# The reciprocal of the softmax sums, moved from VectorE to GpSimd as a power of minus one

**Trace summary.** How to read it: one execution, slowest core, us unless ns; L and a number is a source line. 1 busy time by engine, 2 the same in 40 slices (tenths; PEclk the granted TensorE clock), 3 DMA queues, 4 the chain that set the end, 5 groups by cost and what they waited for, 6 DMA issues and landing times. The chain is left out here.

```text
span 2937.4 us, 43030 instructions
## 1 busy us (share of the span) xinstructions
PE 2450.5 (83%) x15138; PEld 1244.2 (42%) x15138; DVE 1727.2 (59%) x2203; ACT 1096.9 (37%) x1819; POOL 412.2 (14%) x348
## 2 busy tenths in 40 slices
PE   6987977766668878996888699999777768899999
PEld 3654334324443334443666433334353354333333
DVE  4976168547963395555999444444464385644444
ACT  4764453204552432335677322222523413311111
POOL 1530010013420000001555100000001102300000
PEclk8998989897997988987999799999877967999999
DMA  4000000164310000000000000000100000000000
GB/s 170 1 2 4 0 1 0 43 188 107 100 38 0 0 0 0 0 0 1 3 2 2 2 0 0 0 0 0 49 0 0 0 0 6 0 7 4 7 4 7
DMA packets 17059, 55.25 MB, mean 19 GB/s; under 512 B 2504, under 2 KB 2504, under 8 KB 16248
## 3 DMA queue, kind: packets, MB, share of 16 engines
q1 hardware_dynamic: 16936, 53.52, 5.9%
HBM read 34.63 MB, written 18.87 MB: 18 GB/s over the span
## 5 line engine op out<-in xcount | busy, mean ns | idle before, releaser
L825 PE MATMUL banks<-h_normed,weights_experts 128*128 (+1 forms) x512 | 263.5, 596 | 5.2 <-PEq L55 5.2
L828 PE MATMUL banks<-h_normed,weights_experts 128*128 (+1 forms) x512 | 262.8, 595 | 0.0
L892 DVE TENSOR_TENSOR l3f_multiplied<-l3f_activated,banks 128x512 f32<-128x512 f32 x128 | 88.0, 687 | 201.7 <-PE banks L830 201.7
L866 ACT ACTIVATE l3f_activated<-banks 128x512 f32<-128x512 f32 x128 | 76.4, 597 | 319.6 <-PE banks L825 319.6
L892 DVE TENSOR_TENSOR l2f_multiplied<-l2f_activated,banks 128x512 f32<-128x512 f32 x128 | 88.0, 687 | 174.1 <-PE banks L830 96.3
L866 ACT ACTIVATE l2f_activated<-banks 128x512 f32<-128x512 f32 x128 | 76.4, 597 | 290.5 <-PE banks L825 290.5
L127 PE MATMUL banks<-x_residual,weights_first 128*128 128x512 f32 (+1 forms) x192 | 120.4, 741 | 49.7 <-PEq L55 49.7
L825 PEld LDWEIGHTS banks<-h_normed,weights_experts 128*128 128x128 f32 x512 | 97.2, 191 | 126.9 <-issue 126.9
L828 PEld LDWEIGHTS banks<-h_normed,weights_experts 128*128 128x128 f32 x512 | 97.8, 191 | 123.6 <-issue 123.6
L839 PE MATMUL banks<-l3f_hidden,weights_experts 128*128 128x512 f32 x256 | 144.0, 644 | 2.2 <-DVE l3f_hidden L897 2.2
L839 PE MATMUL banks<-l2f_hidden,weights_experts 128*128 128x512 f32 x256 | 138.1, 621 | 4.6 <-DVE l2f_hidden L897 4.6
(11 more groups left out here) (488 smaller groups left out, 4939.4 us busy)
## 6 DMA issues: line engine op xcount, KB each, us to landing
relative_scores<-l1r_rows SPq DMA_DIRECT2D x64, 256.0 KB, 3.3
l1x_rel<-relative_scores SPq DMA_DIRECT2D x64, 256.0 KB, 3.9
weights_shared<-packed_shared SPq DMA_DIRECT2D x1, 4255.0 KB, 22.8
weights_experts<-packed_l3f SPq DMA_DIRECT2D x1, 3472.0 KB, 10.8
weights_experts<-packed_l2f SPq DMA_DIRECT2D x1, 3076.0 KB, 29.6
x_residual<-x_in SPq DMA_DIRECT2D x1, 2048.0 KB, 7.9
ctx_features<-ctx_in SPq DMA_DIRECT2D x1, 2048.0 KB, 13.1
y_out<-x_residual SPq DMA_DIRECT2D x8, 256.0 KB, 2.0
```

The lines of the kernel that those rows point to most:

```text
L825: m = nc.tensor.matmul(k.bank(i % 2), w1, hg)
L828: m = nc.tensor.matmul(k.bank(2 + i % 2), w3, hg)
L866: ins = nc.scalar.activation(a[:, i % 2], k.bank(i % 2), func)
L892: nc.vector.tensor_tensor(m1[:, i % 2], a[:, i % 2], k.bank(2 + i % 2), ALU.mult)\
```

**Timings so far.**

| what | value |
|---|---|
| median of three runs | 2939.21 us |
| the profiled execution | 2939.15 us |
| its span in the profile | 2937.4 us |
| TensorE (PE) busy | 2450.5 us, 83% |
| VectorE (DVE) busy | 1727.2 us, 59% |
| ScalarE (ACT) busy | 1096.9 us, 37% |
| GpSimd (POOL) busy | 412.2 us, 14% |
| granted TensorE clock, mean | 0.909 |

**Computes.**

```python
dots = jnp.einsum('bhqd,bhkd->bhqk', q, k) * scale
dots_aux = jnp.einsum('bhqd,bhkd->bhqk', q, ka) * scale
p = jax.nn.softmax(dots, axis=-1)
pa = jax.nn.softmax(dots_aux, axis=-1)
h_main = jnp.einsum('bhqk,bhkd->bhqd', p, v)
h_aux = jnp.einsum('bhqk,bhkd->bhqd', pa, va)
gate = jax.nn.sigmoid(g).reshape(1, H, 1, 1)
out = h_main * (1.0 - gate) + h_aux * gate
...
return out @ Wo + bo
```

**Change tried.** GpSimd takes each tile's sums to the power of minus one, against a small tile of minus ones that it fills once per attention, and waits for the end of that instruction before it multiplies. VectorE no longer takes the reciprocal. GpSimd now waits for the sums where it waited for the reciprocals.

```diff
@@ softmax_attention
         small = st.sb(tag + "_small", [128, 3, 4, H])
+        minus_one = st.sb(tag + "_minus_one", [128, H])
@@ block.gpsimd
                 def normalise(it, m):
+                    pool.wait_ge(sum_ready, count(unit(it, m) + 1))
+                    nc.gpsimd.tensor_tensor(small[:, 2, m % 4], small[:, 1, m % 4], minus_one[:, :], ALU.pow).then_inc(r_ready, 1)
                     pool.wait_ge(r_ready, count(unit(it, m) + 1))
                     p = prob[:, m % 4]
                     nc.gpsimd.tensor_tensor(p, p, small[:, 2, m % 4].unsqueeze(2).broadcast_to([128, H, S]),
...
                 stage(0, 0, 0)
+                nc.gpsimd.memset(minus_one[:, :], -1.0)
                 nc.gpsimd.memset(ve[:, :, :, :], 0.0).then_inc(zeroed, 1)
@@ block.vector
                     nc.vector.tensor_reduce(small[:, 1, m % 4], prob[:, m % 4], AX.X, ALU.add).then_inc(sum_ready, 1)
-                    dve.wait_ge(sum_ready, count(n + 1))
-                    nc.vector.reciprocal(small[:, 2, m % 4], small[:, 1, m % 4]).then_inc(r_ready, 1)
-
```

**Effect.** The kernel now needs 3.6% more time.

The changed kernel takes 3046.82 us (3041.19 to 3048.87), the kernel before 2938.94 us in the same comparison: a ratio of 1.0365, 95% interval 1.0345 to 1.0386. It is 108 us slower, where I had forecast 21 us faster.

What follows compares the result with a forecast made beforehand. VectorE was taken to bound the gated and relative attention, with TensorE beside it in the first. Gains of 13, 6 and 2 us summed to 21 us, with the power hidden on GpSimd, giving 2918 us, range 2904 to 2955 us.

Steps and rivals of the forecast that it cites:

- What VectorE's relief is worth: Three attention loops: dropping VectorE's reciprocal frees some 0.20 us per tile; gated gains 13, relative 6, first 2 us.
- The price of the power: GpSimd, ahead of each multiplication: a 128x16 power, 20 to 40 times dearer per column, takes 0.6 to 1.2 us with wait.
- What is hidden: GpSimd, per tile: about 1.1 us of delay is free in latency, 1.9 us idle; power free up to about 1.5 us.
- The rival: GpSimd in all three attentions: a 3 us power makes it the bound, 5.3 us per tile, 118 us more; slower 0.32.

**Why the prediction was wrong.**

The kernel became slower, 3046.82 us against 2938.94 us, because the power on GpSimd takes 2.90 us for its 16 columns. GpSimd then needs 5.1 us for each tile (2.90 power, 1.90 multiplication, 0.31 as the share of a copy, and small gaps), and the turns took 4.3, 5.1 and 4.1 us before in the three attentions. In the gated attention it ran almost without a pause, 298.0 busy of 300 us, and TensorE waited for its tiles. With a multiplication of the same size in the power's place, all else alike, the kernel took 2926.35 us; with the reciprocal left on VectorE and a power added that nobody waits for, 3024.66 us. The power's time is the cause, and most of it, 86 of 108 us, acts by filling GpSimd, as it came with no tile waiting for the power.

Point by point:

- **What VectorE's relief is worth: too large, but of the right sign.** I counted 21 us for the reciprocals taken off VectorE. With them gone and a 0.22 us multiplication on GpSimd instead, 12.6 us came (interval 9 to 21 us). I had said 0.20 us per tile; by the traces, one execution each, the gated attention gave 0.16 and the relative one 0.12. In the gated one the record of VectorE's maximum behind the removed reciprocal grew from 1.16 to 1.22 us, which is about the missing part. In the relative one 14 of the 32 subtractions of VectorE started during a copy on GpSimd and took 1.49 to 1.50 us, where they took 1.22 to 1.25 us before. The first attention, where TensorE was busy for 93% of the time, gained nothing.
- **The price of the power: this step failed.** Nothing in the profile before priced a power, and I scaled from the multiplication, with a factor of 20 to 40 per column that no row supported, to 0.6 to 1.2 us. It measured 2.90 us. Two sizes (16 columns and 8, 1.64 us) give 0.158 us per column and about 0.4 us fixed, if the cost is a straight line; the multiplication costs (1.90 - 0.22) / 1008 = 0.0017 us per column, so the factor is about 95. The range rested on a guess at the one number that the result hung on; my chance of 0.32 for slower was too small for that.
- **What is hidden: right in kind, its size left open.** I said that up to about 1.5 us a power would cost nothing, by GpSimd's idle time of 1.9 us per tile. That 2.90 us doesn't fit follows from this sum, and it came out. With a power of half the columns, 1.64 us, the gated loop was 4.20 us per tile, 0.12 above before and 0.28 above the loop with the small multiplication, although GpSimd was busy for only 168.11 of 200 us there. So a power begins to cost somewhere between 0.22 and 1.64 us, and no run narrows it.
- **The rival was right.** I named a power of 3 us, with GpSimd at 5.3 us per tile as the bound, and 118 us more, 3057 us. The loops measured 5.14 to 5.32 us per tile, and 108 us. The longest of them, the relative one, isn't explained by GpSimd's sum alone: eight of its multiplications started during a subtraction of VectorE and took 2.27 to 2.43 us instead of 1.90, in all 3.5 us more on the busiest engine of a loop that became 6.4 us longer.

The Trainium skill (GPSIMD Engine Reference, section 3.1, Elementwise — side-by-side cycle accounting) puts a two-input elementwise operation at about 2.6 cycles of 1.2 GHz per element. By that page a column of such work would be an estimate of 0.0022 us, and 16 of them 0.035 us. The multiplication here took 0.0017 us per column, about a quarter less, and the power with 0.158 us is far outside of it.

**What to carry to other kernels.**

An engine that is idle for nearly half of a loop (1.9 of 4.1 us here) can take over work only up to that idle time per turn, so price the operation in its new form on the new engine before anything else: here 0.25 us on VectorE became 2.90 us on GpSimd, in 128 turns. When a forecast hangs on one unknown duration, compute the break-even duration first (here about 1.5 us by the sum, and a power of 1.64 us cost the gated loop 0.12 us per tile) and give the chances by how likely it is to be passed. To find out whether a slower loop suffers from latency or from an occupied engine, put the suspected instruction where nobody waits for its result, and see whether the time comes back; here 86 of 108 us of the loss stayed.

**What the runs showed of the hardware.**

**A power on GpSimd is about 95 times as dear per column as a multiplication.** 128x16 took 2.90 us, 128x8 took 1.64 us; a multiplication of 128x16 took 0.22 us and of 128x1024 1.90 us. The real sums and a constant tile of threes cost the same, 2.90 us.

**VectorE and GpSimd shut each other out when VectorE reads two tiles from SBUF.** With the power taken of only 8 of the 16 columns (1.64 us), VectorE's 1.23 us subtraction in the relative attention started during GpSimd's multiplication in nearly every turn and had a median of 2.35 us. It goes the other way too: the copy on GpSimd, 0.61 us before, had a median of 1.61 us in that kernel. The two instructions before, then with the power on 8 columns:

```profile
L572 DVE TENSOR_TENSOR l1x_probs<-l1x_probs,l1x_small x32: 1224/1225/1252, 679.1 to 841.3; 128x1024 f32<-128x1024 f32 x32
L309 POOL COPY l1x_source_twice<-ctx_features x16: 609/612/616, 668.0 to 835.9; 128x512 f32<-128x512 f32 x8, 128x512 f32 x8
...
L577 DVE TENSOR_TENSOR l1x_probs<-l1x_probs,l1x_small x32: 1224/2354/2367, 683.5 to 868.3; 128x1024 f32<-128x1024 f32 x32
...
L310 POOL COPY l1x_source_twice<-ctx_features x16: 610/1607/1614, 672.4 to 863.6; 128x512 f32<-128x512 f32 x8, 128x512 f32 x8
```

Whether they meet, and which of them waits, depends on the phase of the two engines. In the changed kernel eight multiplications started during a subtraction, and there the multiplication was the one that took longer, up to 2.43 us for 1.90, while the subtraction never took over 1.23 us:

```profile
730.10 1.22 DVE L576 TENSOR_TENSOR l1x_probs<-l1x_probs,l1x_small 128x1024 f32<-128x1024 f32 x1
...
730.74 2.35 POOL L319 TENSOR_TENSOR l1x_probs<-l1x_probs,l1x_small 128x1024 f32<-128x1024 f32 x1
```

The Trainium skill (SBUF — State Buffer, section SBUF: two separate sides) calls the port pair that both use "an **exclusive lock**, not a bandwidth split", which the instruction that starts first gets for its whole length, and names instructions of VectorE with two SBUF inputs against one of GpSimd that reads SBUF. The rows above agree for the multiplication and the copy. The same subtraction in the gated attention, with one input in PSUM, kept its 1.23 us in all 64 turns of the kernel with 8 columns.

**The long power doesn't shut VectorE out.** In the changed kernel's relative attention the subtraction ran at its full speed inside a power:

```profile
802.70 2.90 POOL L316 TENSOR_TENSOR l1x_small<-l1x_small,l1x_minus_one 128x16 f32<-128x16 f32 x1
...
804.13 1.23 DVE L576 TENSOR_TENSOR l1x_probs<-l1x_probs,l1x_small 128x1024 f32<-128x1024 f32 x1
```

It starts 1.43 us into the power and ends before it. In the kernel with a power that nobody waits for, 30 of the 32 subtractions start 0.16 to 0.87 us into a power, and none of the 32 takes over 1.23 us; those powers keep their 2.90 us as well. By the rule of the Trainium skill (SBUF — State Buffer, section SBUF: two separate sides) the power of the rows above would hold the pair till 805.60, so here the measurement differs from it. Why a power doesn't hold VectorE up is not shown.
